# Graph layer on one core: the output bias made by VectorE, two groups normalised without 1/std, scratch banks of group products reassigned

### What does this kernel compute?

```python
h = relu(layernorm(x))                       # x: 4096 x 256 float32
mask = (adj > 0)                             # adj: 4096 x 4096 int32, zeros and ones
agg = mask @ h / max(mask.sum(1), 1)
self_f = h @ W_self + b_self                 # 256 x 256
nb_f = agg @ W_nb + b_nb                     # 256 x 256
out = concat([self_f, nb_f]) @ W_comb + b_comb   # W_comb: 512 x 256
return x + relu(out)
```

### What was edited?

- The 16 one-column matmuls of TensorE that make the bias (`bias_column`) are gone. GpSimd's queue loads W_comb turned, the row of b_self and b_nb, and b_comb; VectorE makes the bias in `make_bias` after `a_side(6)`. The row of biases lies in a part of `h_t` that `x_last` covers too, so the load of `x_last` now waits for `bias_ready`; it stands in GpSimd's program ahead of the store and the spread load of block 0's degrees.
- Groups 0 and 1 are normalised with the mean alone; z gets 1/std at its copy out of PSUM, and s in `xs` by `scale_s`, with rows spread by an extra DMA. One chain of 1/std now covers groups 0 to 2.
- The s products of groups 0 to 2 use banks 0 to 3, and their order on TensorE, ScalarE and VectorE is changed. The counts of unit 3 and `degrees(0)` come after the last group.

```diff
-CHAINS = ((0, 2), (2, 3), (3, 5), (5, 8))
+CHAINS = ((0, 3), (3, 5), (5, 8))
+UNSCALED = 2
...
         def s_bank(g, half):
-            if g in (0, 2):
-                return bank[g + half]
-            return turn_bank(6 * g + 6 + half) if g < LATE else bank[6 + half]
+            return bank[2 * (g % 2) + half] if g < LATE else bank[6 + half]
...
-            spread_first()
-            pool.wait_ge(s_ready, 8)
+            pool.dma_start(bias[:], b_comb).then_inc(b_comb_landed, 16)
+            pool.wait_ge(s_ready, 10)
             spread_rstd(2, 7, 1)
+            pool.dma_start(rstd_wide[:, 3, :], b_row.broadcast_to([P, COLS])).then_inc(b_landed, 16)
+            pool.wait_ge(mean_added, GROUPS - LATE)
+            pool.dma_start(mean_wide[:], w_turned).then_inc(w_turned_landed, 16)
 
             pool.wait_ge(low_ready, GROUPS)
             pool.dma_start(x_out(0), x_t[:, :, :, x_cols(0)]).then_inc(xt_landed, 16)
             pool.wait_ge(s_ready, 2 * GROUPS)
+            pool.wait_ge(bias_ready, 1)
             pool.dma_start(x_last, x_t[:, :, :, x_cols(BLOCKS - 1)]).then_inc(xt_last_landed, 16)
...
-            normalise(0)
             act.wait_ge(ws_folded, 1)
             nc.scalar.copy(ws.rearrange("p c n -> p (c n)"), ps_ws[:, :]).then_inc(ws_ready, 1)
+            normalise(0)
             normalise(1)
-            store_rows(0, 12)
             take_s(0, 0)
+            take_s(0, 1)
+            store_rows(0, 16)
             normalise(2)
...
+            def scale_s(g):
+                dve.wait_ge(rstd_landed[3], 16)
+                dve.wait_ge(s_ready, 2 * g + 2)
+                s = xs[:, g, :].rearrange("p (h n) -> p h n", h=2)
+                nc.vector.tensor_tensor(s, s, rstd_wide[:, g:g + 1, :].broadcast_to([P, 2, COLS]),
+                                        ALU.mult).then_inc(s_scaled, 1)
+
+            def make_bias():
+                dve.wait_ge(w_turned_landed, 16)
+                dve.wait_ge(b_landed, 16)
+                for half in range(2):
+                    last = nc.vector.scalar_tensor_tensor(
+                        out=mean_wide[:, half, :], in0=mean_wide[:, half, :], scalar=1.0, in1=rstd_wide[:, 3, :],
+                        op0=ALU.mult, op1=ALU.mult, accum_out=bias_sum[:, half:half + 1])
+                last.then_inc(bias_summed, 1)
+                dve.wait_ge(bias_summed, 1)
+                dve.wait_ge(b_comb_landed, 16)
+                nc.vector.tensor_tensor(bias[:], bias[:], bias_sum[:], ALU.add).then_inc(bias_ready, 1)
...
+            take_ht(0, 0)
+            take_moments(2)
+            take_ht(0, 1)
             dve.wait_ge(colsum_ready, 1)
...
-            take_ht(0, 0)
-            take_moments(2)
-            take_ht(0, 1)
...
+            take_ht(1, 0)
+            take_ht(1, 1)
             take_moments(3)
             take_moments(4)
             means(0, LATE, LATER)
-            take_z_first(0)
-            take_ht(1, 0)
-            take_z_first(1)
-            take_ht(1, 1)
...
+            for side in range(2):
+                take_z_first(side)
...
             for u in range(FIRST[1], UNITS):
                 a_side(u)
+                if u == FIRST[1] + 2:
+                    make_bias()
...
-            bias_column(0)
+            for c in range(KC):
+                last = fold(ws_t, wc_own, ps_ws, c)
+            last.then_inc(ws_folded, 1)
...
             transpose_h(0, 0)
-            bias_column(1)
             transpose_h(0, 1)
             pe.wait_ge(wn_first_ready, 1)
             make_z(0)
+            transpose_h(1, 0)
+            transpose_h(1, 1)
             pe.wait_ge(ws_ready, 1)
             pe.wait_ge(wn_ready, 1)
             make_s(0, 0)
+            make_s(0, 1)
...
             for g in range(GROUPS - LAG, GROUPS - 1):
                 sum_group(g)
+            sum_group(GROUPS - 1)
             pe.wait_ge(column_ready, 1)
             pe.wait_ge(s_ready, 2 * GROUPS)
             degrees(0)
-            sum_group(GROUPS - 1)
```

More of the change, by code:

```diff
@@ L59, in block_of, with gnn_kernel @@
     return max(b for b in range(BLOCKS) if FIRST[b] <= u)
-def gnn_kernel(nc, x_nat, x_turned, x_t, adj_t, w_near, w_own, b_columns, out):
+def gnn_kernel(nc, x_nat, x_turned, x_t, adj_t, w_near, w_own, w_turned, b_row, b_comb, out):
     D = 256
@@ L105, in gnn_kernel @@
         bias = sb("bias", [P, KC], F32)
+        bias_sum = sb("bias_sum", [P, KC], F32)
         unscale_col = sb("unscale_col", [P, 1], F32)
@@ L113, in gnn_kernel @@
         near = stage[:, 0:1024].rearrange("p (c k n) -> p c k n", c=KC, k=2)
-        own_w, own_b = stage[:, 1024:2048], stage[:, 2048:2054]
+        own_w = stage[:, 1024:2048]
         wn_t = near[:, :, 0, :]
@@ L118, in gnn_kernel @@
         wc_own = own_w[:, 512:1024].rearrange("p (c n) -> p c n", c=KC)
-        b_cols, b_comb_cols = own_b[:, 0:4], own_b[:, 4:6]
         abs_wn = stage[:, 2304:2816].rearrange("p (c n) -> p c n", c=KC)
@@ L135, in rstd_place @@
         def rstd_place(g):
-            if g == 0:
-                return (0, LATER - LATE)
+            if g < UNSCALED:
+                return (0, LATER - LATE + g)
             return (1, 3 + g - LATE) if g < LATER else (2, g - LATER)
@@ L167, in gnn_kernel @@
         misc = bank[7]
-        ps_wn, ps_ws, ps_colsum, ps_cols = bank[0], bank[1], bank[2], bank[3]
+        ps_wn, ps_ws, ps_colsum, ps_unscale = bank[0], bank[1], bank[2], bank[3]
         def turn_bank(n):
@@ L184, in rstd_slot @@
         def rstd_slot(g):
-            return (g - LATE + 2) % 4
+            return g if g < UNSCALED else (g - LATE + 2) % 4
         def product_out(b, p):
@@ L204, in gnn_kernel @@
         own_landed = sem("own_landed")
-        bias_landed = sem("bias_landed")
+        b_landed = sem("b_landed")
+        b_comb_landed = sem("b_comb_landed")
+        w_turned_landed = sem("w_turned_landed")
+        bias_summed = sem("bias_summed")
+        bias_ready = sem("bias_ready")
         raw_landed = [sem(f"raw_landed{i}") for i in range(RAWS)]
@@ L235, in gnn_kernel @@
         wn_ready = sem("wn_ready")
-        cols_summed = sem("cols_summed")
-        cols_ready = sem("cols_ready")
+        unscale_in_psum = sem("unscale_in_psum")
+        unscale_col_ready = sem("unscale_col_ready")
         moments_ready = sem("moments_ready")
@@ L252, in gnn_kernel @@
         s_in_psum = sem("s_in_psum")
-        s_first_ready = sem("s_first_ready")
+        s_scaled = sem("s_scaled")
         s_ready = sem("s_ready")
@@ L397, in spread_rstd @@
                                .broadcast_to([P, n, COLS])).then_inc(rstd_landed[i], 16)
[L399 to L404, removed]
             nc.gpsimd.memset(columns[:], 0.0).then_inc(late_cleared, 1)
@@ L417, in _ @@
             pool.wait_ge(half_neg_ready, 1)
-            mean_of(0)
-            mean_negated(0).then_inc(shift_ready, 1)
+            for g in range(UNSCALED):
+                mean_of(g)
+                mean_negated(g).then_inc(shift_ready, 1)
             chain_guess(0)
[L421 to L425, removed]
             mean_of(2)
             mean_negated(2)
-            chain_newton(1)
+            chain_newton(0)
             shift_by(2)
-            chain_guess(2)
+            chain_guess(1)
             pool.wait_ge(rows_stored[0], 64)
@@ L433, in _ @@
             spread_mean(4)
-            chain_newton(2)
-            chain_guess(3)
+            chain_newton(1)
+            chain_guess(2)
             pool.wait_ge(rows_stored[1], 64)
@@ L440, in _ @@
             spread_mean(6)
-            chain_newton(3)
+            pool.wait_ge(s_in_psum, 6)
+            spread_rstd(3, 0, 2)
+            chain_newton(2)
             pool.wait_ge(rows_stored[2], 64)
-            pool.wait_ge(s_in_psum, 6)
+            pool.wait_ge(s_scaled, 2)
             spread_rstd(1, 5, 2)
             spread_mean(7)
-            spread_first()
-            pool.wait_ge(s_ready, 8)
+            pool.dma_start(bias[:], b_comb).then_inc(b_comb_landed, 16)
+            pool.wait_ge(s_ready, 10)
             spread_rstd(2, 7, 1)
+            pool.dma_start(rstd_wide[:, 3, :], b_row.broadcast_to([P, COLS])).then_inc(b_landed, 16)
+            pool.wait_ge(mean_added, GROUPS - LATE)
+            pool.dma_start(mean_wide[:], w_turned).then_inc(w_turned_landed, 16)
             pool.wait_ge(low_ready, GROUPS)
@@ L478, in normalise @@
                                          bias=shift[:, g, k:k + 1],
-                                         scale=rstd[:, g, k:k + 1] if g > 0 else 1.0).then_inc(h_ready, 1)
+                                         scale=rstd[:, g, k:k + 1] if g >= UNSCALED else 1.0).then_inc(h_ready, 1)
             def take_z(g):
-                if g >= LATE:
-                    act.wait_ge(rstd_ready, 6 if g < LATER else 8)
+                if g < UNSCALED:
+                    act.wait_ge(rstd_ready, 2)
+                elif g >= LATE:
+                    act.wait_ge(rstd_ready, 4 if g < LATER else 6)
```

(85 more changed lines are left out.)

### What did one profiled run look like?

The page is one execution under the profiler, slowest core; times in us unless marked ns, Lnnn a source line. Parts: engine busy times, 40 slices in busy tenths (PEclk is TensorE's granted clock), DMA queues, the critical chain, the costliest instruction groups (busy, mean ns, idle before and its releaser), DMA issues.

```text
span 274.7 us, 3919 instructions
## 1 busy us (share of the span) xinstructions
PE 268.7 (98%) x1460; PEld 161.1 (59%) x1460; DVE 235.1 (86%) x406; ACT 171.6 (62%) x137; POOL 46.4 (17%) x114
## 2 busy tenths in 40 slices
PE   8899999999999999999999999999999999999994
PEld 7767667677678844444444444444444444478883
DVE  0698998399799999399999799988979998798886
ACT  2436699568697666668666666665656666575140
POOL 1388774021000211010020000002000000200000
PEclk9999999999999999999999999999999999999999
DMA  6996699847453999999999999999999999993132
GB/s 215 416 415 258 212 412 347 308 137 241 146 210 107 345 401 304 421 421 420 423 372 391 428 401 392 401 393 398 383 420 425 376 386 392 407 382 129 41 115 76
DMA packets 16571, 88.37 MB, mean 322 GB/s; under 512 B 2472, under 2 KB 2984, under 8 KB 8360
## 3 DMA queue, kind: packets, MB, share of 16 engines
q1 hardware_dynamic: 12672, 76.55, 71.1%
q0 software_dynamic: 3424, 11.55, 11.5%
q10 hardware_dynamic: 456, 0.03, 0.1%
HBM read 83.89 MB, written 4.23 MB: 321 GB/s over the span
## 4 chain that ended last, share of the span: by engine, by line
PE 66%; DVE 18%; DMA 8%; issue 4%; ACT 2%; ACTq 1%; SPq 0%; POOL 0%; DVEq 0%; POOLq 0%
PE bank L989 59%; DMA h_t<-rows_dram 3%; PE bank L930 3%; DMA xs<-x_nat 2%; DVE xs L647 2%; DVE ops L691 2%; DMA rows_dram<-rows 2%; DVE xs L640 2%; ACT parts L498 1%; DVE moments L607 1%; PE bank L945 1%; PE bank L968 1%; PE bank L912 1%; ACTq L511 1%; DVE counts_pair L709 1%
## 5 line engine op out<-in xcount | busy, mean ns | idle before, releaser
L989 PE MATMUL bank<-mask,ops 128*128 128x512 f16 (+1 forms) x896 | 171.1, 352 | 0.0
L530 ACT ACTIVATE mask<-raw,steep_bias 128x2048 f16<-128x2048 int32 x64 | 125.5, 1999 | 45.2 <-PE bank L989 40.7
L989 PEld LDWEIGHTS bank<-mask,ops 128*128 128x128 f16 x896 | 87.4, 98 | 82.2 <-issue 0.6
L697 DVE TENSOR_TENSOR mask<-mask 128x1024 f16<-128x1024 f16 x32 | 21.9, 685 | 5.1 <-ACT mask L530 5.1
L968 PE MATMUL bank<-mask,ops 128*128 128x256 f16 x224 | 25.4, 273 | 0.3 <-DVE ops L691 0.3
L968 PEld LDWEIGHTS bank<-mask,ops 128*128 128x128 f16 x224 | 21.8, 98 | 5.6 <-issue 2.9
L702 DVE TENSOR_TENSOR mask<-mask 128x1024 f16<-128x1024 f16 x32 | 22.1, 692 | 1.1
L700 DVE TENSOR_TENSOR mask<-mask 128x1024 f16<-128x1024 f16 x32 | 21.9, 685 | 0.0
L698 DVE TENSOR_TENSOR mask<-mask 128x1024 f16<-128x1024 f16 x32 | 21.9, 684 | 0.0
L468 POOL DMA_DIRECT2D out<-parts x12 | 6.5, 545 | 83.5 <-DVE parts L795 83.5
L713 DVE TENSOR_TENSOR counts<-counts,counts_pair 128x1024 f16<-128x1024 f16 x27 | 18.7, 692 | 0.9
(11 more groups left out here) (121 smaller groups left out, 222.3 us busy)
## 6 DMA issues: line engine op xcount, KB each, us to landing
raw<-adj_t SPq DMA_DIRECT2D x64, 1024.0 KB, 7.8
parts<-x_t POOLq DMA_DIRECT2D x3, 1024.0 KB, 7.7
raw<-x_nat SPq DMA_DIRECT2D x5, 512.0 KB, 10.2
xs<-x_turned SPq DMA_DIRECT2D x5, 512.0 KB, 10.2
out<-parts POOLq DMA_DIRECT2D x8, 256.0 KB, 7.0
xs<-x_nat SPq DMA_DIRECT2D x3, 512.0 KB, 7.6
mean_wide<-rows_dram POOLq DMA_DIRECT2D x6, 256.0 KB, 5.8
h_t<-rd_dram POOLq DMA_DIRECT2D x3, 512.0 KB, 8.6
```

What stands on the lines that cost most here:

```text
L530: nc.scalar.activation(mask[:, u % RING, A11:A22 + 1, s * COLS:(s + 1) * COLS], raw[:, step % RAWS, :].rearrange("p (q n) -> p q n", q=4), ...
L697: nc.vector.tensor_tensor(m[:, S1], m[:, A21], m[:, A22], ALU.add).then_inc(s1_ready, 1)
L989: last = nc.tensor.matmul(product_out(b, p), ops[:, o, t, part, :], mask[:, u % RING, slot, left:left + WIDTHS[b]], start=(t == 0 and part ...
```

### How fast was the old version?

| | |
|---|---|
| time, median of 3 (lowest to highest) | 277.0 us (275.28 to 277.28) |
| profiled execution, its time and its span | 276.5 us, 274.7 us |
| PE busy | 268.7 us, 98% |
| DVE busy | 235.1 us, 86% |
| ACT busy | 171.6 us, 62% |
| POOL busy | 46.4 us, 17% |
| DMA | 88.37 MB, mean 322 GB/s |
| L989, the matmuls of blocks 1 to 4 | 171.1 us, x896 |

### What was predicted before the run?

TensorE was taken to bound the kernel, busy without a gap from about 12 us. 277.0 - 1.0 removed + 1.0 early delay + 6.9 stall = 283.9, taken as 283.5 us, range 280 to 286.5.

### Faster or slower?

Change in run time: +5.2%.

The changed kernel takes 290.81 us (median of 6 runs, 289.49 to 292.96) against 276.76 us before: 1.0517 times as long, 95% interval 1.0487 to 1.0548. The profiled executions took 289.56 and 276.5 us, with spans of 287.8 and 274.7 us, so 13.1 us are to be found in the trace; the medians lie 14.05 us apart.

A forecast was written before the change was run, and what follows sets the result against it.

The forecast's parts named there:

- a late x load holds up the spread of the degrees: Block 0's degrees: GpSimd waits for the bias before the last x load, so their spread lands near 125.0 instead of 115.84 us.
- The stall: TensorE in block 1 wants S2 of unit 8 at 121.5 us, gets it at 128.4: about 6.9 us lost.
- the 8.6 us: Time from x load issue to the degrees' store landing, seen in block 1 before and assumed for block 0's store.
- the early part: Before block 1: about 1 us of removed work and wait against about 1 us of added delay, so no net change.
- perhaps absorbed: Part of the early delay might not show, so the sum of 283.9 us was taken as 283.5.
- The forecast gain of 0.8 us: Early TensorE work: removing the second set of bias columns saves about 0.8 us; the first set ran during a wait anyway.
- The forecast delay: Groups 3 and 4: VectorE's means and ScalarE's row stores come about 2 us later, costing TensorE about 1 us.
- The 0.26 us wait before the last group sum: TensorE's wait ahead of the last group sum should go, part of the about 1 us gained early.
- The rival of no stall: Degrees' store and spread pass the x load, landing some 7 us sooner; TensorE never stalls: 276.2 us. No separate chance given.

### Why was the prediction right in direction and wrong in size?

**The cause was named: a late x load holds up the spread of the degrees.** The prediction said that GpSimd, made to wait for the bias ahead of the last block's x load, would store block 0's degrees and load them spread late, that VectorE waits for that spread in its program order, and that TensorE would then stall in block 1 for S2 of unit 8, a sum of mask quarters that VectorE makes behind the spread. The trace shows just that, a wait of 10.24 us in a kernel that is 13.1 us longer. With the wait for the bias and the x load moved behind the spread the kernel took 277.95 us against 276.26 for the kernel before, and the stall was gone; with one wait added to the kernel before, which holds its x load until VectorE's `a_side(6)` is all but done, it took 286.46 us, 10.2 us more. The main cause of the slowdown is the place of one wait in GpSimd's program.

**The stall was mis-sized: 10.2 us, not 6.9.** This is the step that failed. The x load was put at 109.2 us and went out at 111.49: block 1 started 1.2 us late, VectorE ran another 0.7 us behind TensorE (it began `a_side(5)` 3.94 us after the start of block 1, 3.23 before; the counts of unit 3 now stand between the last group and `a_side(4)`), and GpSimd issued 0.5 us after the bias was done. From the x load to the end of the store it took 10.5 us (111.49 to 122.01), not the 8.6 us copied from the store of the next block in the kernel before. Why it took longer is not shown. The load ahead was the smaller one, 512 KB against 1 MB, but it had a start of only 0.7 us on the store, against 2.2. A longer start does not settle it: in the kernel with the wait and the x load moved behind the spread, the store of the next block went out 2.4 us behind its x load and landed 12.1 us after it. In the kernel before, the store of block 0's own degrees had taken 11.4 us (97.23 to 108.67), behind two x loads. The spread took 7.5 us, not 7.2. So VectorE went on at 129.56 instead of 125.0 us, while TensorE wanted S2 only 1.2 us later than forecast. With only the x load moved behind the spread, and the wait for the bias left in place, TensorE waited 7.1 us: 3.1 us of the stall come from the load right ahead of the store, 7.1 from the wait for the bias.

In the traces the loss is 13.1 us and the forecast had 6.5. The stall makes 3.3 us of the difference, the rest of block 1 1.65 and the early part 1.2, which are explained below, and 0.4 us had been taken off as perhaps absorbed.

On the queue the Trainium skill, "DMA: Bandwidth & Descriptors", section "Two DMAs through the same engine are not ordered", says that descriptors of one queue on one DMA engine start in order and that nothing orders DMAs across the engines. The runs are in line with the first half and do not show the order itself: a store of 2 KB took 9.8 us right behind a load of 512 KB and 6.8 us without it.

**What follows the stall was left out of the sum.** In the kernel before the granted clock was 1.00 in every stretch that was read. In the changed kernel TensorE stood idle from 122.7 us; the clock was 1.00 until 125 us and 0.50 from 126 to 136 (1.2 GHz instead of 2.4), so that the first matmuls after the wait, which ended at 132.96, ran at half speed. Block 1 lost 1.65 us beyond the wait. The Trainium skill, "TensorE: Matmul & The Clock Gate", section "Why this matters for your kernels", warns that idle gaps between bursts of matmuls bring the lower clock back, and this trace agrees. Most of these 1.65 us would have been lost at full clock too: with the wait filled by 44 spare matmuls the clock stayed at 1.00 and 80 matmuls ran 1.47 us faster, but 1.09 us returned as a wait for VectorE's counts, which were late by the same spread. In that pair of traces about 0.2 us are left for the clock.

**The early part was put at no net change and cost about 1.2 us.** The forecast gain of 0.8 us from the second set of bias columns did not come. Without the columns TensorE waited 1.2 us for the first h, and z of group 0 started at 13.43 us instead of 13.53: the eight small matmuls of that set had run while TensorE waited anyway. Up to z of group 2 the changed kernel was 0.5 us ahead (29.36 against 29.83). The forecast delay did come: ScalarE started on h of group 3 at 36.34 instead of 34.39 us and TensorE waited 1.12 us for it, with 1.0 forecast, and the s product of group 4 waited another 0.41 us for a PSUM bank. These steps are read from the trace; no run took them apart. The 0.26 us wait before the last group sum went, as forecast. With the late part mended the whole was 0.48% longer than before (0.20 to 0.77%), about 1.3 us (1.7 by the medians).

**The rival of no stall**, by which the degrees' store and spread would go by the x load in the queue, would have given 276.2 us. They did not land sooner, and even with the load out of the store's way the wait for the bias made TensorE wait 7.1 us.

### What carries over to other kernels?

When a buffer gets a second use, the wait that guards it stands in some queue's program, and all that follows in that queue inherits it: put the guarded transfer behind the ones that another engine will soon wait for. A tiny DMA on a critical chain is not priced by its bytes: the stores of the degrees, 2 or 4 KB each, took 3.8 to 11.4 us in the six traces here, so take a range for them, from several rows, and not one row. Work removed from the busiest engine is worth nothing where that engine would wait for its input at that point, as with the eight small matmuls here.

### What did the runs show of the hardware that was not expected?

A store of 512 numbers took 6.8 us with nothing large right ahead of it in its own queue, while the profile's busy share of the DMA engines was 0.87 to 1.02. A half-speed stretch after a wait can cost less than its own length when the engine that caused the wait is still behind: in one pair of traces, matmuls that ran 1.47 us faster let the next block start only about 0.2 us earlier.
